# A mixture-of-experts layer: the first expert tile in fp32 on raw weights, its weights split afterwards

### What is the reference?

```python
x = x + tanh(g_xattn) * xattn(layernorm(x), ctx, ctx, mask, W_out, scale, log_C)
# feed-forward: xn = layernorm(x)
top_w, top_idx = top_k(xn @ W_gate, 2);  top_w = softmax(top_w)
for e in range(8):
    h = gelu(xn @ W_in[e] + b_in[e])        # 256 -> 1024
    y = h @ W_out[e] + b_out[e]             # 1024 -> 256
    out = out + combine[..., e, None] * y
x = x + tanh(g_ffn) * out
```

### What does the change do?

Tile 0 is multiplied in fp32, from an unsplit copy of the turned slots (`xs_full`), the raw weights and the unsplit GELU output (`hid`): 16 matmuls a product in place of 48. VectorE no longer splits expert 0's weights in the attention steps. ScalarE makes their high copies behind the GELUs of tile 0, and VectorE subtracts the low parts, w_in ahead of the low parts of tile 1 and w_out behind tile 1's output rows. Expert 0's tile in the loop waits for both (`first_split`). SyncE issues expert 2's weight loads behind the slots of expert 0, when both are split.

```diff
@@ sync
             base_rows(B - 1)
-            sp.wait_ge(w_split, 1)
-            sp.dma_start(w_in_raw[0][:, :, :], w_in_view[2]).then_inc(w_in_in[0], 16)
-            sp.dma_start(w_out_raw[0][:, :, :], w_out_view[2]).then_inc(w_out_in[0], 16)
             sp.wait_ge(plan_done, 1)
...
             slots_then(0, 0, weights=False, filled=all_sent)
+            sp.wait_ge(first_split, 2)
+            sp.dma_start(w_in_raw[0][:, :, :], w_in_view[2]).then_inc(w_in_in[0], 16)
+            sp.dma_start(w_out_raw[0][:, :, :], w_out_view[2]).then_inc(w_out_in[0], 16)
             load_slots(1)
@@ scalar
+            def full_gelus(pairs):
+                for m in pairs:
+                    act.wait_ge(h_done, m + 1)
+                    for k in range(2):
+                        ins = act.activation(hid[:, 2 * m + k, :], HB[m][:, k * SLOT:(k + 1) * SLOT],
+                                             ACT.Gelu, bias=b_in_now[0][:, 2 * m + k:2 * m + k + 1])
+                    ins.then_inc(gelu_full, 1)
+
             act.wait_ge(b_in_done, EARLY)
-            gelus(0, 0, (0,))
+            full_gelus((0,))
             xn2_turned(B - 1)
-            gelus(0, 0, (1, 2, 3))
+            full_gelus((1, 2, 3))
+            act.activation(w_in_sb[0][:, 0, :, :], w_in_raw[0][:, :, :], ACT.Copy).then_inc(w_in_high, 1)
+            act.activation(w_out_sb[0][:, 0, :, :], w_out_raw[0][:, :, :], ACT.Copy).then_inc(w_out_high, 1)
+            act.activation(warm[:, :], scal2[:, 0:1], ACT.Copy).then_inc(gelu_high, HP)
             gelus(1, 1, range(HP))
@@ vector
-            def first_weights(b):
...
+            def first_biases():
...
+            def low_first_w_in(c):
+                dve.wait_ge(w_in_high, 1)
+                ins = dve.tensor_tensor(w_in_sb[0][:, 1, c, :], w_in_raw[0][:, c, :], w_in_sb[0][:, 0, c, :], ALU.subtract)
+                if c == 1:
+                    ins.then_inc(first_split, 1)
+
+            def low_first_w_out(c):
...
-                first_weights(b)
+                if b == B - 1:
+                    first_biases()
...
-            turned(0, between=last)
+            dve.wait_ge(tx_done, 1)
+            dve.tensor_copy(xs_full[:, :, :], HB[HP - 1].rearrange("p (c q) -> p c q", c=DC)).then_inc(xs_t_done, 1)
+            attend(last)
             keep_tail(0)
...
-            low(0, 0)
             meta(0, 0)
+            dve.memset(warm_v[:, 0:1], 0.0).then_inc(hid_low, HP)
+            dve.memset(warm_v[:, 1:2], 0.0).then_inc(w_split, 1)
             choose(last)
-            low(1, 0)
             low_next_w_in(1)
             slots(last)
-            low(2, 0)
-            low(3, 0)
             turned(1)
...
             weigh_bias(1, 1)
+            for c in range(2):
+                low_first_w_in(c)
             for m in range(HP):
                 low(m, 1)
             turned(2)
             keep_tail(2)
             rows_out(1)
+            for c in range(2):
+                low_first_w_out(c)
@@ tensor
+            def full_first_product(ms):
+                for m in ms:
+                    for c in range(DC):
+                        ins = pe.matmul(HB[m // 2][:, (m % 2) * SLOT:(m % 2 + 1) * SLOT],
+                                        w_in_raw[0][:, c, m * P:(m + 1) * P], xs_full[:, c, :],
+                                        start=(c == 0), stop=(c == DC - 1))
...
+            def full_second_product():
+                for s in range(SS):
+                    for m in range(FC):
...
+                        ins = pe.matmul(YB[s][:, 0:D], hid[:, m, s * P:(s + 1) * P], w_out_raw[0][:, m, :],
+                                        start=(m == 0), stop=(m == FC - 1))
+                    ins.then_inc(y_done, 1)
...
-            pe.wait_ge(w_split, 1)
+            pe.wait_ge(w_in_in[0], 16)
+            pe.wait_ge(w_out_in[0], 16)
             pe.wait_ge(xs_t_done, 1)
-            first_product(0, 0, (0, 1, 2))
+            full_first_product((0, 1, 2))
             rank(last - 1)
...
             pe.wait_ge(rank_read, LATE + 1)
-            second_product(0, 0)
+            full_second_product()
...
                 with pe.Fori(first, end) as t:
...
+                    if e == 0:
+                        pe.wait_ge(first_split, 1)
                     pe.wait_ge(xs_t_done, t + 1)
                     first_product(i, t, range(FC))
                     turn_slots(t + 1)
+                    if e == 0:
+                        pe.wait_ge(first_split, 2)
                     second_product(i, t)
```

More of the change, by code:

```diff
@@ L131, in flamingo_layer @@
         warm = sb("warm", [P, 1])
+        warm_v = sb("warm_v", [P, 2])
         b_out_sb = sb("b_out_sb", [P, E, D])
@@ L157, in flamingo_layer @@
         hid = sb("hid", [P, FC, SLOT])
+        xs_full = sb("xs_full", [P, DC, SLOT])
         hid_parts = sb("hid_parts", [P, 2, FC, SLOT], f32r)
@@ L214, in flamingo_layer @@
         meta_step, b_wgt_done, y_sent = sems("meta_step", "b_wgt_done", "y_sent")
+        first_split = sem("first_split")
         front_out, closed, next_high, next_low = sems("front_out", "closed", "next_high", "next_low")
@@ L729, in b_in_of @@
                 dve.tensor_copy(b_in_now[i][:, :], b_in_sb[:, bass.ds(e, 1), :].squeeze(1)).then_inc(b_in_done, 1)
-            def first_weights(b):
[L733 to L752, removed]
+            def first_biases():
+                dve.wait_ge(bias_in, 32)
+                for e in range(EARLY):
+                    b_in_of(e, e)
+            def low_first_w_in(c):
[4 more added lines that the diff above has]
+            def low_first_w_out(c):
+                dve.wait_ge(w_out_high, 1)
+                half = slice(c * HP, (c + 1) * HP)
+                ins = dve.tensor_tensor(w_out_sb[0][:, 1, half, :], w_out_raw[0][:, half, :],
+                                        w_out_sb[0][:, 0, half, :], ALU.subtract)
+                if c == 1:
+                    ins.then_inc(first_split, 1)
             def half_of_w_in(i, c):
@@ L862, in turned @@
                     attend(between)
-                dve.wait_ge(xs_high, t + 1)
+                dve.wait_ge(xs_high, t)
                 dve.tensor_tensor(xs_t[:, 1, :, :], turned_x, xs_t[:, 0, :, :], ALU.subtract).then_inc(xs_t_done, 1)
@@ L1142, in _ @@
                 step(b)
+            def full_first_product(ms):
[4 more added lines that the diff above has]
+                                        start=(c == 0), stop=(c == DC - 1))
+                    if m % 2:
+                        ins.then_inc(h_done, 1)
+            def full_second_product():
+                for s in range(SS):
+                    for m in range(FC):
+                        if m % 2 == 0 and s == 0:
+                            pe.wait_ge(gelu_full, m // 2 + 1)
+                        ins = pe.matmul(YB[s][:, 0:D], hid[:, m, s * P:(s + 1) * P], w_out_raw[0][:, m, :],
+                                        start=(m == 0), stop=(m == FC - 1))
+                    ins.then_inc(y_done, 1)
             def turn_slots(t):
@@ L1199, in _ @@
             gate(last - 1)
-            pe.wait_ge(w_split, 1)
+            pe.wait_ge(w_in_in[0], 16)
+            pe.wait_ge(w_out_in[0], 16)
             pe.wait_ge(xs_t_done, 1)
-            first_product(0, 0, (0, 1, 2))
+            full_first_product((0, 1, 2))
             rank(last - 1)
-            first_product(0, 0, (3,))
+            full_first_product((3,))
             turn_xn2(last)
-            first_product(0, 0, (4,))
+            full_first_product((4,))
             gate(last)
-            first_product(0, 0, (5, 6))
+            full_first_product((5, 6))
             rank(last)
-            first_product(0, 0, (7,))
+            full_first_product((7,))
             pe.wait_ge(xn2_t_done, B)
```

### Where does the old version spend its time?

The page is one execution under the profiler, slowest core; times in us unless marked ns, Lnnn a source line. Parts: engine busy times, 40 slices in busy tenths (PEclk is TensorE's granted clock), DMA queues, the critical chain, the costliest instruction groups (busy, mean ns, idle before and its releaser), DMA issues.

```text
span 342.3 us, 9546 instructions
## 1 busy us (share of the span) xinstructions
PE 320.4 (94%) x3364; PEld 299.1 (87%) x3364; DVE 259.8 (76%) x706; ACT 195.5 (57%) x369; POOL 133.2 (39%) x181
## 2 busy tenths in 40 slices
PE   7589998999899999999999999999999999999990
PEld 7467777677669999999999999999999999999990
DVE  2766799986799986489698699788798878885550
ACT  1798887788796364366346426634653563366340
POOL 2433387756667873213303303331232133113312
PEclk9899999999999999999999999999999999999997
DMA  6999843256137555394383573771349244224212
GB/s 174 316 297 305 267 125 133 80 173 217 68 102 251 187 127 104 83 266 62 77 261 62 139 208 55 196 190 22 57 122 249 28 64 79 45 31 63 50 14 31
DMA packets 35309, 46.03 MB, mean 134 GB/s; under 512 B 3151, under 2 KB 31055, under 8 KB 35151
## 3 DMA queue, kind: packets, MB, share of 16 engines
q1 hardware_dynamic: 24456, 30.57, 29.9%
q0 software_dynamic: 7088, 9.51, 16.2%
q10 hardware_dynamic: 3735, 5.55, 5.2%
HBM read 29.49 MB, written 16.13 MB: 133 GB/s over the span
## 4 chain that ended last, share of the span: by engine, by line
PE 60%; DVE 14%; ACT 9%; issue 6%; POOL 4%; DMA 3%; DVEq 2%; SPq 0%; POOLq 0%; ACTq 0%
PE bank L1152 25%; PE bank L1166 17%; PE bank L1173 9%; ACT probs L505 4%; ACT probs L515 4%; PE bank L993 3%; DVE bn L601 2%; POOL slot_rows L379 2%; DVE hid_parts L885 1%; DVE x_all L653 1%; DMA x_all<-x 1%; DVE pay L663 1%; PE bank L1068 1%; DVE q_t L634 1%; DMA slot_rows<-pay,slot_i 1%
## 5 line engine op out<-in xcount | busy, mean ns | idle before, releaser
L573 ACT ACTIVATE hid_parts<-bank,b_in_now 128x256 fp32r<-128x256 f32 x152 | 66.4, 509 | 110.1 <-PE bank L1152 110.1
L457 POOL DMA_INDIRECT out<-y_sb,dest_i x38 | 60.8, 1601 | 152.0 <-DVE y_sb L905 145.9
L1152 PE MATMUL bank<-xs_t,w_in_sb 128*128 128x256 f32 x912 | 112.0, 281 | 0.0
L1152 PEld LDWEIGHTS bank<-xs_t,w_in_sb 128*128 128x128 f32 x912 | 109.4, 188 | 0.0
L1166 PE MATMUL bank<-w_out_sb,hid_parts 128*128 128x256 f32 x608 | 79.8, 283 | 0.0
L1166 PEld LDWEIGHTS bank<-w_out_sb,hid_parts 128*128 128x128 f32 x608 | 74.7, 189 | 0.0
L573 ACT ACTIVATE hid<-bank,b_in_now 128x256 f32<-128x256 f32 x152 | 67.0, 521 | 0.0
L885 DVE TENSOR_TENSOR hid_parts<-hid,hid_parts 128x512 fp32r<-128x512 f32 x76 | 50.4, 687 | 12.5 <-ACT hid L573 12.5
L1173 PE MATMUL bank<-w_out_sb,hid_parts 128*128 128x256 f32 x304 | 42.9, 282 | 0.1
L1173 PEld LDWEIGHTS bank<-w_out_sb,hid_parts 128*128 128x128 f32 x304 | 38.9, 189 | 0.7 <-DVE hid_parts L885 0.6
L379 POOL DMA_INDIRECT slot_rows<-pay,slot_i x32 | 34.5, 1078 | 9.8 <-issue 6.6
(11 more groups left out here) (127 smaller groups left out, 368.7 us busy)
## 6 DMA issues: line engine op xcount, KB each, us to landing
w_in_raw<-w_in SPq DMA_DIRECT2D x6, 1024.0 KB, 6.3
w_out_raw<-w_out SPq DMA_DIRECT2D x6, 1024.0 KB, 9.8
xs<-slot_rows SPq DMA_DIRECT2D x20, 260.0 KB
slot_rows<-pad SPq DMA_DIRECT2D x17, 260.0 KB, 4.0
w_in_raw<-w_in ACTq DMA_DIRECT2D x2, 1024.0 KB, 7.8
out<-x_all SPq DMA_DIRECT2D x8, 256.0 KB, 3.7
w_out_raw<-w_out ACTq DMA_DIRECT2D x2, 1024.0 KB, 9.3
keys_raw<-keys_dram SPq DMA_DIRECT2D x8, 240.0 KB, 10.3
```

The lines of the kernel that those rows point to most:

```text
L457: pool.indirect_dma_start(out=out, out_offset=bass.IndirectOffsetOnAxis(ap=dest_i[:, s:s + 1], axis=0), in_=y_sb[:, s, :], in_offset=None, ...
L573: ins = act.activation(out[:, 2 * m + k, :], HB[m][:, k * SLOT:(k + 1) * SLOT], ACT.Gelu, bias=b_in_now[i][:, 2 * m + k:2 * m + k + 1])
L1152: ins = pe.matmul(HB[m // 2][:, (m % 2) * SLOT:(m % 2 + 1) * SLOT], w_in_sb[i][:, w_part, c, m * P:(m + 1) * P], xs_t[:, x_part, c, :], st ...
```

### How long did it take before?

| | |
|---|---|
| median of three runs | 344.0 us |
| profiled execution, its own time | 344.23 us |
| its span in the profile | 342.3 us |
| TensorE matmul busy | 320.4 us (94%) |
| VectorE busy | 259.8 us (76%) |
| ScalarE busy | 195.5 us (57%) |
| mean granted TensorE clock | 0.988 of full speed |
| DMA, mean over the span | 134 GB/s |
| xs from slot rows, SyncE queue | 20 loads of 260 KB |
| w_in and w_out, SyncE queue | 6 and 6 loads of 1024 KB |

### Faster or slower?

Slower: a run takes 2.9% more time than it did.

The changed kernel takes 353.96 us (median of four runs, 352.9 to 355.43) against 343.84 us before (four runs, 343.41 to 344.1): 10.1 us or 2.9% slower, ratio 1.0293 with a 95% interval of 1.0275 to 1.0311. The profiled execution of after took 352.9 us with a span of 350.9 us, 8.6 us more than the span before. It is the fastest of the four; what makes the others up to 2.5 us longer is not shown.

The account below looks back on a forecast made before the run. Bound by a chain of waits through VectorE, ScalarE and short TensorE pieces until about 100 us, then by TensorE. A 1.5 us gain and the slots' stall net 6.8 us later: 350.5 us, range 344.5 to 355 us.

Parts of the forecast that it names:

- a gain of 1.5 us: Whole kernel before the stall: attention time returned, less the fp32 matmuls and late w_in halves, leaves it 1.5 us faster.
- The stall: TensorE in tile 2: tile 3's slots land at about 144.3 us, leaving the kernel 6.8 us later in all.
- That the queue serves in order: SyncE's loads: the slots' 260 KB, behind expert 2's 2 MB of weights, land another 1.1 us after them.
- The prediction's rival: SyncE's queue serves weights and slots at once: the 1.5 us gain remains, 342.5 us; chance of a faster kernel 0.15.
- The attention gain: Attention steps: splits of 6.9 us leave the chain of waits, about 5.5 us comes back, as ScalarE has little idle time.
- The fp32 tile: Tile 0 on TensorE: fp32 matmuls at about 0.5 us each make its two products some 3.5 us longer together.
- the late w_in halves: VectorE ahead of tile 1's low parts: these halves may add 0.5 us.
- The sum: Whole kernel: the 1.5 us gain and the stall together leave it 6.8 us later, predicted as 350.5 us.

### Why was the prediction right in direction and short in size?

The main cause, as forecast: the slots of tile 3 were held in SyncE's program order and queue behind expert 2's weight loads, which wait for the split that the change made late. TensorE idled for 8.12 us in the middle of tile 2 and then lost 1.56 us at a lower clock. With that one slot load issued ahead of the wait, and all else of the change in place, the kernel took 343.52 us against 353.96 us, level with the kernel before (ratio 0.9997, 0.9982 to 1.0013). With the load issued behind the wait but ahead of the weights it took 347.48 us, with a gap of 3.69 us; of these about 1.6 us are SyncE reading the place and the number of the expert's tiles between the wait and the load. The 2 MB ahead of the slots make the rest of the 8.12 us. Apart from the stall the change brings nothing here: 1.60 us gained in the attention stand against 1.75 us lost in the fp32 tile, where the prediction expected a gain of 1.5 us.

- **The stall.** The prediction had the slots land at about 144.3 us, with TensorE needing them 1.5 us ahead of the 137.5 us of before: 8.3 us. Measured: 8.12 us, turned at 145.37 us and needed at 137.25 us. The wait and its path were right, but that the two figures lie so close is luck, as the parts were off in opposite ways. The weights were requested at 135.47 us and not at 132.9 us: the early gain was smaller, and VectorE waited 1.02 us, until 132.2 us, for tile 0's output rows to be written. The loads then took 9.9 us from the first weight request to the slots' landing, and not 11.4 us. And TensorE needed the slots 1.25 us later than forecast.
- **That the queue serves in order.** The slots landed 0.7 us behind w_out although requested 2.47 us behind it. The prediction's rival, that weights and slots share the queue at once and 342.5 us result, is ruled out by the pair of runs: with the two weight loads issued behind the slots instead of ahead of them, the same load landed within 3.8 us of its issue (137.02 to 140.81 us) and not after 7.0 us. The Trainium skill, DMA: Bandwidth & Descriptors, section Queues, rings and completion order, says that SyncE's loads share one queue row and that each DMA engine consumes its descriptors in ring order; the trace agrees, with 7.0 us against 3.8 us.
- **The attention gain: mis-sized.** 5.5 of 6.9 us were expected back; at tile 0 the changed kernel was 1.60 us ahead. VectorE lost 4.63 us of work in four steps that became 1.88 us shorter, and 2.11 us in the next, which became 0.15 us shorter (0.43 us had been lost ahead of the first changed step). The step that failed was taking ScalarE's idle time as the only room left: ScalarE worked 37.19 us of the 46.58 us that these four steps took before, TensorE 42.4 us. So at most 4.2 us could come back, and TensorE's turns with VectorE (the softmax sums, the projection, the choice of experts) became the chain: in the chain of waits of these four steps ScalarE's tanh and exponential had the largest shares before (15.8% and 13.4%), and TensorE's projection and sums have them after (12.8% and 8.8%). In the last step the gain ended at a wait for the projection and at tile 0's slots. Why 1.88 us came back and not 4.2 us is read from these chains; no run tested it apart.
- **The fp32 tile: mis-sized the other way.** 3.5 us were expected, 1.75 us measured (from tile 0's first matmul to tile 1's 15.84 us against 14.09 us, and 15.84 us again in a run with the fp32 tile but the splits left in the attention). The 0.5 us per matmul were read from a group of four, with the end of its last one in the 2.01 us; in a row of sixteen one takes 0.42 us (112.76 to 119.48 us), where an fp32r matmul takes 0.12 us (48 in 5.75 us). The Trainium skill, FP8 and Floating Point Precision, section TensorE Precision Notes, says that true fp32 goes through the array in four passes; the trace shows a ratio of 3.5 and, since three fp32r products are replaced, 16% more time for the second product with its waits (6.72 against 5.79 us). The 0.5 us that the late w_in halves were to add did not show: tile 1 took 11.91 us against 12.30 us before, when TensorE waited 0.37 us in it for tile 2's slots.
- **The clock: left out.** The prediction gave the gap its own length and nothing behind it. Tile 2 lost 1.67 us more, 1.56 us of it behind the gap, where the granted clock was 0.50 (1.2 GHz) and back at 1.00 (2.4 GHz) by 150.4 us.
- **The sum.** 8.3 − 1.5 = 6.8 us was forecast; on the 344.0 us of before this is 350.8 us, where 350.5 us was written. Tile 2 began 0.24 us early and not 1.5 us; with 8.12 and 1.67 us this makes the 9.55 us by which tile 3 began late. Of these 0.54 us came back in tile 3, where the kernel before had a short wait of TensorE for VectorE that is now hidden: tile 4 starts at 164.79 us against 155.78 us. The span is 8.6 us longer in the profiled execution, the fastest of its four, and the median of four runs 10.1 us.

### What carries over to other kernels?

When work is moved to a later point, follow every buffer that it frees: what waits for it, on which queue, and what stands behind that wait in program order, for one late semaphore there delays loads that have nothing to do with it. Put the load that is needed next ahead of the wait and of the bulk; here that was worth 10.4 us. Look also at what stands between that wait and the load: with the weights no longer ahead of the slots, SyncE's reading of the number of tiles was about 1.6 us of the 3.69 us gap. And a removed piece on the chain of waits gives back no more than the busiest other engine of that stretch leaves free, and it can give less: four steps with 4.63 us less of VectorE's work became 1.88 us shorter, where TensorE, 91% busy before, had left 4.2 us.

### What did the runs show of the hardware beyond expectation?

A gap of 8.12 us on TensorE brought the granted clock from 1.00 to 0.50 within the gap, and the 24 matmuls behind the slots' turn took 4.25 us where they take 3.08 us at full clock; a gap of 3.69 us in the same place left the clock at 1.00 and the same 24 matmuls at 3.09 us. So of two stalls that differ by 4.4 us the longer one made the span 6.1 us longer (350.9 against 344.8 us). The Trainium skill, TensorE: Matmul & The Clock Gate, Part 1, says that "the default state is throttled, and activity releases the throttle"; the longer gap agrees, with 0.50 behind it and 1.00 by 150.4 us.
